# Layer 0's attention: decay product on GpSimd, clip one unit ahead, scores two units ahead

**Profile.** The page is one execution under the profiler, slowest core; times in us unless marked ns, Lnnn a source line. Parts: engine busy times, 40 slices in busy tenths (PEclk is TensorE's granted clock), DMA queues, the critical chain, the costliest instruction groups (busy, mean ns, idle before and its releaser), DMA issues. The chain is left out here.

```text
span 3565.3 us, 70512 instructions
## 1 busy us (share of the span) xinstructions
PE 2737.2 (77%) x17730; PEld 1978.2 (55%) x17730; DVE 2380.0 (67%) x8156; ACT 1817.9 (51%) x4276; POOL 1096.7 (31%) x1397
## 2 busy tenths in 40 slices
PE   4888888643766739999999578849688888889585
PEld 2555555432355626666666467734465566557585
DVE  5888888845454448888888722343588888888523
ACT  3666666503321138777777334423577777763121
POOL 2222222102115431111110271631555445520535
PEclk9965555555678955555555599969555555559698
DMA  3112211095006722111111177826455555546365
GB/s 84 37 35 44 44 35 35 18 421 247 0 31 179 196 60 46 36 36 36 36 36 36 64 212 196 226 75 273 109 137 134 134 132 135 127 113 101 119 185 154
DMA packets 499678, 388.29 MB, mean 109 GB/s; under 512 B 168150, under 2 KB 452412, under 8 KB 497492
## 3 DMA queue, kind: packets, MB, share of 16 engines
q1 hardware_dynamic: 485076, 356.11, 36.4%
q0 software_dynamic: 14336, 29.39, 2.8%
HBM read 183.70 MB, written 201.65 MB: 108 GB/s over the span
## 5 line engine op out<-in xcount | busy, mean ns | idle before, releaser
L552 ACT ACTIVATE scratch<-scratch 128x256 f32<-128x256 f32 x1536 | 695.9, 500 | 511.4 <-POOL scratch L736 223.5
L424 PE MATMUL bank<-ident,scratch 128*128 128x128 f32 x3072 | 829.3, 423 | 101.3 <-DVE scratch L620 84.7
L424 PEld LDWEIGHTS bank<-ident,scratch 128*128 128x128 f32 x3072 | 536.8, 212 | 414.3 <-ACT scratch L552 207.2
L620 DVE SCALAR_TENSOR_TENSOR scratch<-bank,scratch 128x512 f16<-128x512 f32 x768 | 524.2, 683 | 36.9 <-ACT scratch L560 23.9
L413 PE MATMUL bank<-keep 48*128 48x256 bf16 x1536 | 452.0, 396 | 65.8 <-issue 52.4
L443 PEld LDWEIGHTS bank<-scratch 128*128 128x128 f16 x6144 | 332.3, 113 | 111.9 <-DVE scratch L626 57.4
L560 ACT ACTIVATE scratch<-bank 128x512 f16<-128x512 f32 x512 | 297.9, 582 | 83.1 <-PE bank L424 68.4
L443 PE MATMUL bank<-scratch 128*128 128x27 bf16 (+1 forms) x6144 | 309.2, 186 | 40.2 <-DVE scratch L626 36.4
L2131 POOL DMA_INDIRECT scratch<-answers,scratch x224 | 211.9, 946 | 264.6 <-DMA answers<-scratch 176.0
L336 POOL CAST scratch<-scratch 128x512 bf16<-128x512 f32 x192 | 102.4, 534 | 579.6 <-ACT scratch L885 486.6
L909 ACT ACTIVATE scratch<-w_iota,scratch 128x256 f32<-128x256 f32 x512 | 275.2, 589 | 1.6 <-DVE scratch L937 1.6
(11 more groups left out here) (270 smaller groups left out, 4273.2 us busy)
## 6 DMA issues: line engine op xcount, KB each, us to landing
numerators<-scratch SPq DMA_DIRECT2D x256, 168.0 KB, 3.0
keep<-operand_rows SPq DMA_DIRECT2D x192, 192.0 KB, 4.3
arena<-in_experts SPq DMA_DIRECT2D x142, 256.0 KB
arena<-in_experts SPq DMA_DIRECT2D x107, 322.0 KB
relative_keys<-scratch SPq DMA_DIRECT2D x32, 832.0 KB, 3.5
dispatched<-arena SPq DMA_DIRECT2D x5, 5120.0 KB, 39.0
answers<-arena SPq DMA_DIRECT2D x5, 5120.0 KB, 100.1
operand_rows<-scratch SPq DMA_DIRECT2D x96, 192.0 KB, 2.1
```

Of the source, the lines that this page charges most:

```text
L424: ins = pe.transpose(self.b_tr[u % 2][:, (e * QT + kt) * P:(e * QT + kt + 1) * P], self.p[:, u % P_RING, e, self.pad + kt * P:self.pad + ( ...
L552: ins = act.activation(self.p[:, u % P_RING, e, self.numbers], self.s[:, u % S_RING, e, :], ACT.Exp, bias=self.ext[:, u % S_RING, e:e + 1] ...
L620: dve.scalar_tensor_tensor(self.pT[:, slot, 1, :], self.b_tr[u % 2][:, :], NUMERATOR_SCALE, self.pT[:, slot, 0, :], ALU.mult, ALU.subtract ...
```

**Timings so far.**

| | before |
|---|---|
| median of 3 runs | 3562.67 us (3551.53 to 3573.31) |
| profiled execution: its time, its span | 3567.13 us, 3565.3 us |
| TensorE busy over the whole span | 2737.2 us (77%) |
| VectorE | 2380.0 us (67%) |
| ScalarE | 1817.9 us (51%) |
| GpSimd | 1096.7 us (31%) |

**Reference program.**

```python
q = x @ Wq; k = x @ Wk; v = x @ Wv
latent_kv = (k + v) @ W_down_kv
k_rec = latent_kv @ W_up_k
v_rec = latent_kv @ W_up_v
qh, kh, vh = (heads(q), heads(k_rec), heads(v_rec))
scale = 1.0 / (jnp.sqrt(jnp.float32(D_MODEL)) + 1e-08)
scores = jnp.einsum('bhqd,bhkd->bhqk', qh, kh) * scale
scores = jnp.clip(jnp.nan_to_num(scores, nan=-1000000000.0), -CLAMP, CLAMP)
decay = jnp.exp(-LAMBDA_DECAY * TIME_STEP * jnp.abs(idx[:, None] - idx[None, :]))
scores = scores * decay[None, None, :, :]
...
attn = jax.nn.softmax(scores, axis=-1)
out = jnp.einsum('bhqk,bhkd->bhqd', attn, vh)
out = out.transpose(0, 2, 1, 3).reshape(B, S, D_MODEL)
x = x + out @ Wo
```

**Patch.**

`Attention` gets a parameter `lead`: TensorE's scores run that many units ahead of its other work of a step, across the end of a sequence too. It is 1 by default and 2 in layer 0, where a step before the change made its own unit's scores. In layer 0 VectorE clips the next unit into one of two `clipped` buffers, GpSimd multiplies the clipped scores of both heads by the decay in one instruction, and VectorE takes both heads' negated maxima of the product in one instruction. The tile `top` and its negation on GpSimd go.

```diff
--- before.py
+++ after.py
@@ -242,12 +242,12 @@
     LAG_T, LAG_R, LAG_PV, LAG_DIVIDE, LAG_TURN, LAG_OUT = 3, 4, 5, 6, 7, 8
     RAW_AT, SPLIT_AT, ROWS_AT, LOAD_AT, PREPARE_AT = 1, 3, 7, 9, 9
 
-    def __init__(self, nc, m, name, weights_ready, raw, v_taken=2, pad=0):
+    def __init__(self, nc, m, name, weights_ready, raw, v_taken=2, pad=0, lead=1):
 
 
         self.nc, self.m, self.name, self.pad = nc, m, name, pad
         self.weights_ready = weights_ready
-        self.raw, self.v_taken = raw, v_taken
+        self.raw, self.v_taken, self.lead = raw, v_taken, lead
         self.proj_steps = raw
         m.fresh()
         half = lambda n: m.carve(n // 2).bitcast(BF16)
@@ -415,6 +415,10 @@
                                 start=True, stop=True)
             ins.then_inc(self.sc_full, 1)
 
+        def rows_ready(b):
+            for loaded in self.rows_loaded:
+                pe.wait_ge(loaded, 2 * 16 * (b + 1))
+
         def transposes(b, u):
             pe.wait_ge(self.p_ready, UNITS * b + u + 1 + S_RING)
 
@@ -467,11 +471,17 @@
         def one(b, j, first, last):
             next_banks = [] if last else banks(b + 1, 1 - j)
 
-            for loaded in self.rows_loaded:
-                pe.wait_ge(loaded, 2 * 16 * (b + 1))
+            if first:
+                rows_ready(b)
+                for u in range(self.lead):
+                    scores(b, j, u)
             for step in self.steps(last):
-                if step < UNITS:
-                    scores(b, j, step)
+                if step + self.lead < UNITS:
+                    scores(b, j, step + self.lead)
+                elif step < UNITS and not last:
+                    if step + self.lead == UNITS:
+                        rows_ready(b + 1)
+                    scores(b + 1, 1 - j, step + self.lead - UNITS)
                 for b_, _, u in self.unit(b, j, step - self.LAG_T, first):
                     transposes(b_, u)
                 for b_, j_, u in self.unit(b, j, step - self.LAG_PV, first):
@@ -716,27 +726,27 @@
 
 def layer0_attention(nc, m, w, weights_ready):
 
-    A = Attention(nc, m, "a0", weights_ready, 3, v_taken=3)
-    clipped = m.carve(2, SEQ)
-    top = m.carve(S_RING, 2)
+    A = Attention(nc, m, "a0", weights_ready, 3, v_taken=3, lead=2)
+    clipped = m.carve(2, 2, SEQ)
     latent = m.carve(2, SEQ)
     wdkv = m.carve(LATENT)
-    wdkv_full, wdkv_ready, top_ready = A.sem("wdkv_full"), A.sem("wdkv_ready"), A.sem("top_ready")
+    wdkv_full, wdkv_ready, weighed = A.sem("wdkv_full"), A.sem("wdkv_ready"), A.sem("weighed")
     scale = 1.0 / (float(np.sqrt(np.float32(D))) + 1e-8)
 
     with nc.Block() as block:
         @block.gpsimd
         def _(pool):
-            pool.sem_inc(A.s_ready, UNITS)
-
-            def negate_top(b, u):
-                U, slot = UNITS * b + u, u % S_RING
-                pool.wait_ge(top_ready, U + 2)
+            def decay(b, u):
+                U, slot, qt = UNITS * b + u, u % S_RING, u // PAIRS
+                pool.wait_ge(A.sc_free, U + 1 + 2)
                 pool.sem_inc(A.pool_fence, 1)
-                pool.tensor_scalar(A.ext[:, slot, :], top[:, slot, :], -1.0, 0.0, ALU.mult, ALU.add)\
-                    .then_inc(A.s_ready, 1)
-
-            A.gpsimd(pool, each_unit=negate_top)
+
+                pool.wait_ge(A.p_ready, U + 1)
+                pool.sem_inc(A.pool_fence, 1)
+                pool.tensor_tensor(A.s[:, slot, :, :], clipped[:, slot, :, :],
+                                   w["decay"][:, qt, :].unsqueeze(1).broadcast_to([P, 2, SEQ]), ALU.mult).then_inc(weighed, 1)
+
+            A.gpsimd(pool, each_unit=decay)
 
         @block.sync
         def _(sp):
@@ -791,25 +801,33 @@
         @block.vector
         def _(dve):
             def weigh(b, j, u, beside):
-                U, slot, qt = UNITS * b + u, u % S_RING, u // PAIRS
-                dve.wait_ge(A.sc_full, U + 1)
-
-                dve.wait_ge(top_ready, U + 1)
+                U, slot = UNITS * b + u, u % S_RING
+                if first_of_all(b, u):
+                    clip(b, u)
+                beside()
+                if not last_of_all(b, u):
+                    clip(b, u + 1)
+                dve.wait_ge(weighed, U + 1)
                 dve.sem_inc(A.fence, 1)
-                dve.tensor_scalar(clipped.rearrange("p e k -> p (e k)"), A.b_score[u % 2][:, :], -CLAMP, CLAMP,
-                                  ALU.max, ALU.min).then_inc(A.sc_free, 1)
-                beside()
-                dve.wait_ge(A.sc_free, U + 1 + 2)
 
                 dve.wait_ge(A.p_ready, U + 1)
                 dve.sem_inc(A.fence, 1)
-                for e in range(2):
-                    ins = dve.tensor_tensor_reduce(A.s[:, slot, e, :], clipped[:, e, :], w["decay"][:, qt, :], 1.0,
-                                                   -3.0e38, ALU.mult, ALU.max, top[:, slot, e:e + 1])
-                ins.then_inc(top_ready, 1)
-
-            dve.sem_inc(top_ready, 1)
-            A.vector(dve, weigh, s_by_vector=False)
+                dve.tensor_reduce(A.ext[:, slot, :], A.s[:, slot, :, :], AX.X, ALU.max, negate=True).then_inc(A.s_ready, 1)
+
+            def first_of_all(b, u):
+                return isinstance(b, int) and UNITS * b + u == 0
+
+            def last_of_all(b, u):
+                return isinstance(b, int) and UNITS * b + u == UNITS * BATCH - 1
+
+            def clip(b, u):
+
+                dve.wait_ge(A.sc_full, UNITS * b + u + 1)
+                dve.sem_inc(A.fence, 1)
+                dve.tensor_scalar(clipped[:, u % 2, :, :].rearrange("p e k -> p (e k)"), A.b_score[u % 2][:, :], -CLAMP, CLAMP,
+                                  ALU.max, ALU.min).then_inc(A.sc_free, 1)
+
+            A.vector(dve, weigh)
 
 
 def layer2_attention(nc, m, w, weights_ready):
```

**Outcome.** The kernel now needs 4.4% more time.

The kernel became slower: 3722.25 us median of 4 runs (3719.76 to 3724.39), against 3565.36 us before in the same comparison. The ratio is 1.0444, with a 95% interval of 1.0410 to 1.0478: 157 us more, where 41 us less was forecast.

A forecast was written before the change was run, and what follows sets the result against it. TensorE was taken to become layer 0's limit at 2.15 us a unit, 2.27 with gaps, against 2.43 before; 0.16 us times 256 units is 41 us less, giving 3521 us, between 3490 and 3562.

The forecast's parts named there:

- 41 us less: Layer 0's attention: 0.16 us a unit saved over 256 units, for a kernel of 3521 us.
- The change acts only in layer 0's attention: Whole kernel: only layer 0's attention changes, about 635 us of the span, 256 units at 2.43 us each.
- The rival named: Layer 0: GpSimd exceeds the unit, TensorE hands turned numerators late; 0.1 us a unit more, 3590 us; slower had chance 0.10.
- its second half: Layer 0, the slower case: TensorE, held to the clip just finished, hands its turned numerators late.
- Layer 0, 2.27 us a unit forecast: Layer 0: TensorE becomes the limit at 2.15 us a unit; with some gaps left, 2.27 us a unit.
- 2.15 us of its own work a unit: TensorE in layer 0: work unchanged by the change, 141.3 us per 160 us.
- VectorE's work, 1.93 us a unit forecast: VectorE in layer 0: own work falls from 2.10 us a unit to about 1.93, with the new maximum at 0.6 us.
- The 0.92 us that the prediction read for the subtractions: GpSimd in layer 0: time of 128x512 subtractions, a guide for the new product beside 1.27 us for a broadcast multiplication.
- The scores, two units ahead, should end the 0.22 us wait: VectorE in layer 0: its clip no longer waits for TensorE's scores, 0.22 us a unit.

**Why the prediction was wrong.**

The main cause of the slower kernel is layer 2, in which the prediction saw no change. The scores' lead is a parameter of the class that layers 2 and 3 share, with a default of 1, while the code before had a lead of none. The kernel after takes 3722 us; with the lead taken from layers 2 and 3 alone it took 3537.5 us, and with the lead put into layer 2 alone the kernel before went from 3575.8 to 3742.2 us (one run), layer 2's scores from 649.9 to 821.1 us. Point by point:

- **"The change acts only in layer 0's attention": wrong, and this is the step that failed.** The diff showed `lead=1` as the default, the general line `scores(b, j, step + self.lead)`, and no condition that leaves the old order for a lead of 1. The 157.3 us are +171.7 between layer 2's first and layer 3's first scores, -26.0 ahead of them and +11.6 behind. All of the sum was worked out for layer 0, and the cost in layer 2 was put at nothing. With the change kept to layer 0 the kernel took the 3537.5 us named above, 38 us less than before, and 3521 us (3490 to 3562) were forecast.
- **The rival named was the wrong one.** The prediction's case for a slower kernel put a loss in layer 0, at 0.1 us a unit, by GpSimd and by TensorE held to the clip just made. The loss came in another layer, by a wait like that of its second half. In layer 2 the scores wait for VectorE's maximum of `u-1`, the transposes of `u-3` stand behind them, and VectorE takes those before the maximum of `u`: one turn was 3.11 us, and the layer went from 154 units in 400 us (308 maxima of one head each) to about 125, that is from 2.60 to 3.2 us a unit. With the transposes put ahead of the scores in TensorE's step, and the lead of one kept, the whole kernel took 3520.9 us. That shows that the loss lay in what stood behind the wait.
- **Layer 0, 2.27 us a unit forecast: close.** 70 units in 160 us are 2.29 us. TensorE, busy 150.83 of 160 us, is nearest to its limit, with the 2.15 us of its own work a unit that the prediction used (150.83 us for 70 units). The layer's gain to layer 2's first scores was 26 us for a forecast of 41; its scores' first-to-last time fell by 33 us.
- **VectorE's work, 1.93 us a unit forecast: too low.** It was 142.74 us for 70 units, or 2.04. The maximum over 512 columns took 678 ns for an assumed 600, and a multiplication of the output by the reciprocals 906 ns for 309. With TensorE the busier engine this changed little.
- **GpSimd.** The product took 1270 ns, as the nearest broadcast multiplication had (1268). The 0.92 us that the prediction read for the subtractions was a mean over two shapes: kept apart, the 128x512 one took 1157 ns before the change and the 128x256 one 692. Read a group marked "(+1 forms)" by form. GpSimd was busy 112.58 of 160 us, and in that stretch no wait of another engine for its product shows; it holds up VectorE's output multiplication, which is told last below.
- **"The scores, two units ahead, should end the 0.22 us wait": only half of it.** With that lead alone, and VectorE's and GpSimd's work as before, the kernel took 3618.6 us, 1.1% more than the kernel before, and layer 0's scores 673.0 us for 618.7. The gain comes from the lead together with the clip a unit ahead or the lighter VectorE; which of the two carries it was not tried apart.

Maximum over 512 columns, clip and output multiplication stand in these groups of VectorE instructions in layer 0, 300 to 460 us, of the kernel after (busy, mean, idle before):

```profile
L815 DVE TENSOR_REDUCE scratch<-scratch 128x2 f32<-128x512 f32 x70 | 47.5, 678 | 0.5
L630 DVE SCALAR_TENSOR_TENSOR scratch<-bank,scratch 128x512 f16<-128x512 f32 x69 | 47.0, 682 | 12.2 <-ACT scratch L570 11.5 <-issue 0.5
L827 DVE TENSOR_SCALAR scratch<-bank 128x512 f32<-128x512 f32 x69 | 46.8, 678 | 0.0
L644 DVE TENSOR_TENSOR scratch<-scratch 128x128 f32<-128x128 f32 x8 | 7.2, 906 | 0.3
```

Idle time of the clip (L827), 18.9 us before the change, is nil. Ahead of the leftover part, the second float16 part that VectorE takes (L630), there are now 12.2 us where there were none, 11.5 of them in 8 waits for ScalarE.

What stays open: layer 3 takes some 10 us more, from its first scores to its last, in all three kernels that hold layer 0's new work (669.5, 672.3 and 673.6 us) than in the three that do not (658.8, 659.4, 659.5 us), and the first of these has no lead in layer 3. So the lead is not what most of these 10 us hang on. Each is one profile, and the cause stays open.

**What to carry to other kernels.**

Before costing a change, list every caller of the function that it touches, and compare the new default with the old behaviour: a default that is not the old behaviour is a change everywhere. Issuing a producer earlier in an engine's program moves its wait for a free buffer ahead of all that stands behind it. Trace that wait back: where the chain returns to the same engine one unit on, its sum is the least time of a unit (3.11 us here, where 2.6 were usual). Put the work that is ready ahead of the early producer (3722 us became 3521 here), or let the consumer free the buffer earlier too, as layer 0's clip does.

**What the runs showed of the hardware.**

- **With a granted clock recorded at half, layer 0 took the same time.** With and without the lead in the other layers layer 0 is the same program. In one profile the granted clock is 1.00 (2.4 GHz) from 300 to 460 us, in the other 0.50 (1.2 GHz); TensorE is busy 94% in both. In the first it is 1.00 from 58 to 520 us; in the second it fell between 100 and 150 us, after TensorE had been busy 36.2 of the 42 us to 100 us. The groups agree all the same: the transposes take 432 and 434 ns, and layer 0's scores 585.8 and 586.2 us from first to last. First the kernel after, then the one with the lead taken from layers 2 and 3; both views are groups of TensorE instructions:

```profile
L428 PE MATMUL bank<-ident,scratch 128*128 128x128 f32 x276 | 76.9, 432 | 0.0
L413 PE MATMUL bank<-keep 48*128 48x256 bf16 x139 | 42.1, 404 | 9.2 <-DVE scratch L827 8.3
```

```profile
L428 PE MATMUL bank<-ident,scratch 128*128 128x128 f32 x276 | 77.0, 434 | 0.0
L413 PE MATMUL bank<-keep 48*128 48x256 bf16 x139 | 42.1, 404 | 9.0 <-DVE scratch L827 8.2
```

  The ends of matmuls are modelled, so the 0.4 us of agreement between the layers' times is the stronger evidence. Whether the matmuls do not gain from the higher clock or the recorded clock was not the one they ran at, no run tells.
- **A VectorE instruction with two inputs in SBUF is held while GpSimd works.** The multiplication of the output (128x128 by a broadcast, L644) took 903 to 908 ns in all 8 cases from 300 to 460 us, in which GpSimd's product ran beside it, and 291 to 322 ns before the change, when only the short negation (0.19 to 0.35 us) did. The maximum, with one input, kept 678 ns. What the Trainium skill says in "GPSIMD Engine Reference", section "Specifications", is that GpSimd's SBUF interfaces are shared with VectorE and contended by VectorE instructions with two SBUF inputs; the 906 ns agree. The timeline of one case in the kernel after:

```profile
313.76 1.27 POOL L746 TENSOR_TENSOR scratch<-scratch,w_decay 128x512 f32<-128x512 f32 x1 [1.05 <-DVE scratch L827]
314.00 0.24 DVE L642 RECIPROCAL scratch<-scratch 128x16 f32<-128x16 f32 x1
...
314.27 0.91 DVE L644 TENSOR_TENSOR scratch<-scratch 128x128 f32<-128x128 f32 x1
...
315.11 0.68 DVE L630 SCALAR_TENSOR_TENSOR scratch<-bank,scratch 128x512 f16<-128x512 f32 x1
```

  It ends at 315.18 us, 0.15 us after GpSimd's product (315.03). The kernel before has another overlap, of GpSimd's subtraction with the multiply-and-max (L807), which also has two inputs in SBUF:

```profile
309.20 1.16 POOL L351 TENSOR_TENSOR scratch<-scratch 128x512 bf16<-128x512 f32 x1
...
310.19 0.44 DVE L807 CUSTOM_DVE_ANT_0 scratch<-scratch,w_decay 128x256 f32<-128x256 f32 x1
...
310.57 0.41 DVE L807 CUSTOM_DVE_ANT_0 scratch<-scratch,w_decay 128x256 f32<-128x256 f32 x1
```

  The first starts 0.17 us before GpSimd's end and takes only 0.03 us more than the second, which has no overlap. One slower rate does not give both cases: the multiplication would have done 0.14 us of its 0.29 us of work in 0.76 us of overlap, the multiply-and-max 0.14 of 0.41 in 0.17. An instruction that stands still until about 0.14 us before GpSimd's recorded end gives both. This is worked out from the traces; no run was made for it.
